# Two queues for the first tile's copies, a new order of the first and last stretch, and joint moments in layer 2

## The edit

- Instance 0's copies are issued by SyncE and ScalarE, and the load of tile 3 comes behind SyncE's share. Three of the copies have semaphores of their own, and dummy matmuls of TensorE are paced by them.
- GpSimd's and VectorE's products of the gate are made a turn later, and so are the column sums and the gate's variance.
- The prologues have a new order; TensorE's now holds part of instance 1's convolution and instance 0's small matmul for the softmax.
- In layer 2 the sum and the sum of squares about zero go into one matmul with two columns; VectorE forms mean and variance of them.
- TensorE makes the convolution of instance 7 in one piece. Its gate product is added on VectorE in halves, in the place of a scaled weight block and matmuls of the gate. GpSimd makes the last step of instance 6.

```diff
+        MOMENTS = slice(VAR.start, VAR.start + 2)
 
         def weights_bank(n):
 
             return zps[0] if n.n == LAST else wps
+
+        def sum_of(n):
+
+            return pre[0] if n.n == LAST else wsum
+
+        def share_bank(n):
+
+            return sps if n.n == LAST else hps
...
+        FIRST_ON_SP = [(0, 0), (1, 0), (2, 0), (3, 0), (0, 1), (1, 1), (0, 3), (1, 3)]
+        FIRST_ON_ACT = [(0, 2), (1, 2), (2, 2), (3, 2), (2, 1), (3, 1)]
+        LAST_ON_ACT = [(2, 3), (3, 3)]
+        PACED = [(2, 0), (3, 0), (0, 1)]
         FIRST_BLOCKS = G * (len(SHIFTS) - 1)
 
+        def copied(n, g, s):
+
+            if n.n == 0 and (g, s) in PACED:
+                return sem(f"paced{PACED.index((g, s))}")
+            return sem(f"rep_last{n.n % REPS}" if s == len(SHIFTS) - 1 else f"rep{n.n % REPS}")
+
 
         def need_first_blocks(eng, n):
 
-            eng.wait_ge(sem(f"rep{n.n % REPS}"), 16 * (n.n // REPS + 1) * FIRST_BLOCKS)
+            if n.n == 0:
+                for i in range(len(PACED)):
+                    eng.wait_ge(sem(f"paced{i}"), 16)
+            on_others = len(PACED) if n.n % REPS == 0 else 0
+            eng.wait_ge(sem(f"rep{n.n % REPS}"), 16 * ((n.n // REPS + 1) * FIRST_BLOCKS - on_others))
...
+                replicate(sp, n, FIRST_ON_SP if n.n == 0 else COPIES)
 
             def store(n):
                 if n.layer == 1:
                     for i, (count, at) in enumerate(n.parts):
-                        sp.wait_ge(sem("fin"), count - TILES)
+                        if n.n == LAST - 1:
+                            sp.wait_ge(sem("fin_pool"), 1)
+                        else:
+                            sp.wait_ge(sem("fin"), count - TILES - (n.n == LAST))
                         sp.dma_start(out[n.tile][:, at], yout[n.tile][:, at]).then_inc(sem(f"store{n.tile}_{i}"), 16)
 
-            run_steps([(load, 1), (load_hw, 0), (load, 2), (load_cat, 0), (load, 3), (replicate_all, 0), (replicate_all, 1)],
+            run_steps([(load, 1), (load_hw, 0), (load, 2), (load_cat, 0), (replicate_all, 0), (load, 3), (replicate_all, 1)],
                       [(replicate_all, 2), (store, -2)],
...
-                need(pool, "pre_c", n - 2)
+                need(pool, "pre_c", n - 1)
...
+            def final(n):
+
+                pool.wait_ge(sem("mty"), n.tile + 1)
+                need(pool, "xnew", n)
+                y = yout[n.tile]
+                g.tensor_scalar(y[:], y[:], 0.5 / GX, mt[:, n.tile:n.tile + 1], ALU.mult, ALU.add).then_inc(sem("fin_pool"), 1)
+
             run_steps([(deviation, 0), (normalise, 0), (half_scale, 0), (deviation, 1), (normalise, 1), (low, 1),
-                       (half_scale, 1), (deviation, 2), (half_scale, 2), (normalise, 2), (low, 2), (gate_columns, 0),
-                       (gate_columns, 1), (totals, 0), (gate_mean, 0), (scale_blocks, 0), (gate_rstd, 0), (scale_bases, 0)],
-                      [(gate_mean, 0), (gate_columns, 1), (deviation, 2), (half_scale, 2), (normalise, 2), (low, 2),
-                       (gate_rstd, 0), (totals, 1)],
-                      [(gate_mean, 0), (gate_rstd, 0)])
+                       (half_scale, 1), (gate_columns, 0), (totals, 0), (deviation, 2), (half_scale, 2), (normalise, 2),
+                       (low, 2), (gate_mean, 0), (scale_blocks, 0), (gate_rstd, 0), (scale_bases, 0)],
+                      [(gate_mean, -1), (gate_rstd, -1), (gate_columns, 0), (deviation, 2), (half_scale, 2), (normalise, 2),
+                       (low, 2), (totals, 0)],
+                      [(gate_mean, -1), (gate_rstd, -1), (gate_columns, 0), (totals, 0), (gate_mean, 0), (gate_rstd, 0),
+                       (final, -1)])
...
+                if n.layer == 1:
+                    a.activation(junk[0][:], x_of(n)[:], ACT.Square, accum_out=sum_sq(n)).then_inc(sem("sqx"), 1)
+                    return
                 need(act, "negm", n)
                 a.activation(junk[0][:], x_of(n)[:], ACT.Square, bias=sm("negm", n),
-                             accum_out=sm("ssq", n)).then_inc(sem("sqx"), 1)
+                             accum_out=sum_sq(n)).then_inc(sem("sqx"), 1)
...
+            def replicate_first(n):
+                replicate(act, n, FIRST_ON_ACT)
+
+            def replicate_last(n):
+                replicate(act, n, LAST_ON_ACT)
...
-            run_steps([(square_x, 0), (high, 0), (square_x, 1), (high, 1), (square_x, 2), (gate_input, 0), (gates, 0),
-                       (softmax_gn_b, 0), (high, 2), (scale_cat, 0), (gate_input, 1), (gates, 1), (gate_input, 2),
-                       (square_x, 3), (slope1, 0), (slope2, 0), (square_gate, 0)],
-                      [(slope2, -1), (gates, 1), (square_gate, 0), (square_x, 2), (exponent, -1),
+            run_steps([(square_x, 0), (high, 0), (square_x, 1), (replicate_first, 0), (high, 1), (replicate_last, 0),
+                       (gate_input, 0), (gates, 0), (softmax_gn_b, 0), (scale_cat, 0), (square_x, 2), (slope1, 0),
+                       (high, 2), (square_x, 3), (slope2, 0), (gate_input, 1), (square_gate, 0), (gates, 1),
+                       (exponent, 0)],
+                      [(slope2, -1), (square_gate, -1), (gates, 0), (square_x, 2), (exponent, -1),
                        (slope1, 0), (constant_terms, -1), (final, -2), (high, 2), (kappa, -1), (tanh_weights, -1),
-                       (gate_input, 2)],
-                      [(slope2, -1), (square_gate, 0), (exponent, -1), (slope1, 0), (constant_terms, -1), (final, -2),
-                       (kappa, -1), (tanh_weights, -1), (half(slope2, 0), 0), (half(slope2, 1), 0), (final, -1),
-                       (exponent, 0), (constant_terms, 0), (kappa, 0), (half(tanh_weights, 0), 0),
+                       (gate_input, 1)],
+                      [(slope2, -1), (square_gate, -1), (gates, 0), (exponent, -1), (slope1, 0), (constant_terms, -1),
+                       (final, -2), (half(slope2, 0), 0), (half(slope2, 1), 0), (square_gate, 0), (exponent, 0),
+                       (constant_terms, 0), (kappa, -1), (tanh_weights, -1), (kappa, 0), (half(tanh_weights, 0), 0),
                        (half(tanh_weights, 1), 0), (half(final, 0), 0), (half(final, 1), 0)])
...
                 need(dve, "var", n)
-                eps = EPS / GX ** 2 if n.layer == 0 else 4 * EPS
-                v.tensor_scalar(sm("veps", n, 2), hps[:, VAR].broadcast_to([P, 2]), eps, None,
+                if n.layer == 0:
+                    v.tensor_scalar(sm("veps", n, 2), hps[:, VAR].broadcast_to([P, 2]), EPS / GX ** 2, None,
+                                    ALU.add).then_inc(sem("veps"), 1)
+                    return
+                mean_scaled, square_scaled = (hps[:, MOMENTS.start + i:MOMENTS.start + i + 1] for i in range(2))
+                need(dve, "gs", n - 4)
+                need(dve, "q", n - 4)
+                v.tensor_scalar(sm("negm", n), mean_scaled, -float(GX ** 2), None, ALU.mult).then_inc(sem("negm"), 1)
+                need(dve, "negm", n)
+                v.scalar_tensor_tensor(sm("var", n), sm("negm", n), mean_scaled, square_scaled, ALU.mult,
+                                       ALU.add).then_inc(sem("var_x"), 1)
+                dve.wait_ge(sem("var_x"), n.tile + 1)
+                v.tensor_scalar(sm("veps", n, 2), sm("var", n).broadcast_to([P, 2]), 0.0, 4 * EPS, ALU.max,
                                 ALU.add).then_inc(sem("veps"), 1)
...
-            def gate_weights(n):
-
-                need(dve, "u", n)
-                v.tensor_scalar(u_blk[:], v_blk[:, n.layer], sm("u", n), None, ALU.mult).then_inc(sem("u_blk"), 1)
...
-            def sum_gate(n):
+            def sum_gate(n, parts=None):
 
                 need(dve, "u", n)
-                need(dve, "pre_c", n)
                 need(dve, "gate", n)
-                need(dve, "w", n - 1)
-                v.scalar_tensor_tensor(wsum[:], gate[n.parity][:], sm("u", n), pre[1][:], ALU.mult,
-                                       ALU.add).then_inc(sem("wsum"), 1)
+                if n.n < LAST:
+                    need(dve, "w", n - 1)
+                for count, at in parts or n.parts:
+                    dve.wait_ge(sem("pre_c"), count)
+                    v.scalar_tensor_tensor(sum_of(n)[:, at], gate[n.parity][:, at], sm("u", n), pre[1][:, at], ALU.mult,
+                                           ALU.add).then_inc(sem("wsum"), 1)
...
-                       (row_sums, 1), (pivot, 1), (low, 0), (moments, 1), (setup_scales, 0), (row_sums, 2), (variance, 1),
-                       (setup_weights, 0), (mean, 2), (column_sums, 0), (setup_vectors, 0),
-                       (variance, 2), (largest_cat, 0), (row_sums, 3), (setup_shares, 0), (column_sums, 1),
-                       (column_sums, 2), (mean, 3), (gate_rows, 0), (prelu1, 0),
-                       (setup_bases, 0), (variance, 3), (gate_rows, 1), (prelu2, 0), (setup_low_blocks, 0)],
```

(124 more changed lines are left out.)

5 lines of the change are left out of this document (removed).

## What the kernel has to compute

```python
def layer(gx, p):                  # gx: groups of 32 channels, 32 x 32 pixels, already normalised
    x_h, x_w = mean(gx, w), mean(gx, h)
    x_h, x_w = split(w_hw @ concat(x_h, x_w) + b_hw)
    gate = gx * sigmoid(x_h) * sigmoid(x_w)
    x1 = (gate - mean(gate)) * rsqrt(var(gate) + 1e-5) * gn_w + gn_b
    br1 = prelu(conv3x3(gx, w_b1) + b_b1) + gx
    br2 = prelu(conv3x3(gx, w_b2, dilation=2) + b_b2) + gx
    x2 = w_cat @ concat(br1, br2) + b_cat
    x11, x21 = softmax(mean(x1)), softmax(mean(x2))
    weights = x11 . x2 + x21 . x1                 # sums over the channels of a group
    return gx * sigmoid(weights)

x = x + layer(group_norm(x), L0)   # 4 x 1024 x 32 x 32, 32 groups of 32 channels
x = x + layer(group_norm(x), L1)
```

## The kernel as it stood

| | before |
|---|---|
| time, median of 2 runs | 145.33 us (145.22 to 145.44) |
| profiled execution, its own time | 145.47 us |
| its span on the slowest core | 143.3 us |
| TensorE matmuls busy | 124.3 us (87%) |
| VectorE busy | 113.0 us (79%) |
| GpSimd busy | 95.3 us (67%) |
| ScalarE busy | 81.1 us (57%) |
| DMA queue of the loads, copies and stores | 22.47 MB, 66.2% of 16 engines |

### Profiler output for the unedited kernel

How to read it: one execution, slowest core, us unless ns; L and a number is a source line. 1 busy time by engine, 2 the same in 40 slices (tenths; PEclk the granted TensorE clock), 3 DMA queues, 4 the chain that set the end, 5 groups by cost and what they waited for, 6 DMA issues and landing times.

```text
span 143.3 us, 3872 instructions; the slowest of 8 cores (142.0 to 143.3 us)
## 1 busy us (share of the span) xinstructions
PE 124.3 (87%) x1442; PEld 65.4 (46%) x1442; DVE 113.0 (79%) x224; ACT 81.1 (57%) x149; POOL 95.3 (67%) x173
## 2 busy tenths in 40 slices
PE   0139996999996989999999999999999999799850
PEld 0129996455542445434544544453444444244420
DVE  0679999649936999998999999999997956736830
ACT  5342358070718738655955695576746635655562
POOL 7760779873989986997699689959986953200000
PEclk9999999999999999999999999999999999999996
DMA  3997999998989046967982979379759960030303
GB/s 133 204 292 233 193 212 182 205 216 172 219 185 210 13 112 153 215 138 173 213 186 58 209 180 205 77 168 213 161 131 207 218 208 0 0 151 0 146 0 146
DMA packets 12130, 22.71 MB, mean 158 GB/s; under 512 B 2256, under 2 KB 4560, under 8 KB 12112
## 3 DMA queue, kind: packets, MB, share of 16 engines
q1 hardware_dynamic: 12112, 22.47, 66.2%
HBM read 2.96 MB, written 2.10 MB: 35 GB/s over the span
## 4 chain that ended last, share of the span: by engine, by line
PE 58%; DVE 11%; DMA 9%; SPq 6%; ACT 5%; issue 5%; POOL 3%; DVEq 0%; POOLq 0%; ACTq 0%
PE zps L950 37%; PE wps L1038 8%; DMA xin<-x_in 5%; SPq L299 5%; PE wps L1027 5%; DMA rep<-hl 4%; ACT slope L559 2%; PE hps L974 2%; DVE pre L860 2%; DVE pre L806 2%; PE hps L1015 1%; DVE xs L751 1%; PE sps L1005 1%; PE hps L989 1%; PE hps L997 1%
## 5 line engine op out<-in xcount | busy, mean ns | idle before, releaser
L950 PE MATMUL zps<-rep,whi 128*32 128x512 f16 (+1 forms) x768 | 64.6, 385 | 1.5 <-DMA rep<-hl 1.5
L950 PE MATMUL zps<-rep,wlo 128*32 128x512 f16 (+1 forms) x384 | 37.9, 383 | 0.0
L950 PEld LDWEIGHTS zps<-rep,whi 128*32 128x32 f16 (+1 forms) x768 | 20.5, 96 | 28.5 <-issue 7.9
L559 ACT ACTIVATE slope<-zps,slope_b,par 128x1024 f32<-128x1024 f32 (+1 forms) x17 | 19.5, 1148 | 14.0 <-PE zps L950 14.0
L806 DVE SCALAR_TENSOR_TENSOR pre<-zps,bias,slope 128x1024 f32<-128x1024 f32 (+1 forms) x17 | 20.7, 1216 | 5.8 <-ACT slope L559 5.7
L423 POOL TENSOR_TENSOR gate<-gx,colp 128x1024 f32<-128x1024 f32 x8 | 19.0, 2370 | 7.3 <-DVE pre L860 7.1
L828 DVE SCALAR_TENSOR_TENSOR gate<-thw,gate 128x1024 f32<-128x1024 f32 x8 | 15.6, 1954 | 0.0
L378 POOL TENSOR_TENSOR small<-small,nums 128x2 f32<-128x2 f32 x8 | 10.6, 1322 | 7.6 <-DVE small L788 7.6
L398 POOL TENSOR_TENSOR hl<-gx,hl 128x1024 f16<-128x1024 f32 x7 | 14.5, 2067 | 0.7 <-ACT hl L524 0.2
L1038 PE MATMUL wps<-wsum,v_blk 128*128 128x512 f32 x28 | 13.7, 613 | 0.0
L950 PEld LDWEIGHTS zps<-rep,wlo 128*32 128x32 f16 (+1 forms) x384 | 10.3, 96 | 7.4
(11 more groups left out here) (155 smaller groups left out, 215.2 us busy)
## 6 DMA issues: line engine op xcount, KB each, us to landing
rep<-hl SPq DMA_DIRECT2D x64, 136.0 KB, 3.1
rep<-hl SPq DMA_DIRECT2D x32, 131.8 KB, 2.5
rep<-hl SPq DMA_DIRECT2D x32, 127.5 KB, 3.0
xin<-x_in SPq DMA_DIRECT2D x3, 512.0 KB, 9.7
out<-xin SPq DMA_DIRECT2D x3, 512.0 KB, 3.1
xin<-x_in SPq DMA_DIRECT2D x2, 256.0 KB, 3.5
w_cat<-cat_in SPq DMA_DIRECT2D x1, 512.0 KB, 10.6
out<-xin SPq DMA_DIRECT2D x2, 256.0 KB, 2.1
```

The source lines that it names most:

```text
L559: a.activation(slope[k][:, at], zps[k][:, at], ACT.Identity, bias=col("slope_b", la, k), scale=vec[f"a_b{k + 1}"][la]).then_inc(sem(f"slop ...
L950: ins = t.matmul(zps[k][g * CG:(g + 1) * CG, half * HALF:(half + 1) * HALF], w[0:used, la, k, d, :], rows, start=(d == 0 and p == 0), stop ...
```

## Timing with the edit

New time over old: 1.0346, so slower.

| | before | after |
|---|---|---|
| time, median | 145.80 us (10 runs) | 151.34 us (11 runs) |
| ratio, 95% interval | | 1.0346 (1.0298 to 1.0393): slower |
| span, slowest core | 143.3 us | 149.9 us |
| spans of all cores | 142.0 to 143.3 us | 145.5 to 149.9 us |
| TensorE, VectorE, GpSimd busy | 124.3, 113.0, 95.3 us | 129.2, 119.2, 98.6 us |

The account below looks back on a forecast made before the run. TensorE, never idle in the steady stretch, and VectorE close behind were taken as the bound. Gains of 4 + 1 + 0.5 + 2 = 7.5 us, less 1 us for VectorE falling behind, gave 6.5 us: 138.8 us, range 135.8 to 142.3.

Parts of the forecast that it names:

- The step on the steady stretch: Layer 2: four mean matmuls go, 1.2 us; VectorE gets one small operation per tile, its slack holding the gain near 1 us.
- a possible gain of 0.5 us: Early wait: the gate's later turn and the new first order may save part of it, 0.5 us.
- The step on the front: Front: two queues issue the twelve copies, ending near 17 us; first convolution at about 21.5 us, 4 us earlier.
- The second half: Front: the second tile's copies leave the queue earlier as well, so most of the 4 us should last.
- the strongest way to a loss: First convolution: fewer dummy matmuls, clock falls, 10 us at half speed, DMA full; about 148 us; slower by over 2%: 0.04.
- The term for the end: End: last convolution ends near 126 instead of 131.5 us, VectorE becomes the limit; 2 of the 5.5 us counted.

## Afterwards

### Why the prediction was wrong

The forecast was 138.8 us, 6.5 us faster; the kernel took 151.34 us, 3.5% slower. Two stretches that were to win time lost it. A turn below is the time from the weights matmul of one instance to that of the next.

**Main cause: the gate's later turn holds VectorE inside the loop that sets each turn.** GpSimd's gate product (2.36 us) used to begin right behind VectorE's sum of the two branches (`sum_second`). Now it stands behind the gate's variance of the instance before, for which GpSimd waits on ScalarE, and begins 0.7 us later against that sum. VectorE then reaches `veps`, two elements per partition, in the midst of it and is held until it ends: 1.17 us, where the one of before, with its source in PSUM, took 0.15. The loop through VectorE, TensorE and ScalarE becomes 13.96 us, where the kernel before took 13.3 to 13.4. Two kernels that differed in the gate's turn alone, both with the queues, the joint moments and the new last stretch but the old first order, took 153.43 and 150.88 us, with turns of 13.96 and 13.24 us and the held instruction at 1.18 and 0.45 us; from the sixth weights matmul to the end they took 28.8 to 31.5 and 27.4 to 28.1 us. That the softmax waits for the gate's variance is not the cause: that was ready 3 us before the softmax began. With the held instruction split into two of one element, these took 0.22 us together, but the hold passed to the next large instructions and the turns took 13.7 and 14.3 us: the place of the product sets the price, and not the one instruction. In the first turn the hold reached 2.08 us (core 1). "SBUF — State Buffer" of the Trainium skill (section "Who interferes with whom") says that VectorE contends with GpSimd for a shared pair of ports when it runs in a two-port mode, or when it has two inputs in SBUF and GpSimd reads SBUF; in a two-port mode the one that issues second blocks fully. The traces fit this: 1.17 us both for the `scalar_tensor_tensor` with two SBUF inputs and for the `tensor_scalar`, whose mode no view shows, while instructions of one element took 0.15 us beside the same product.

**The step on the steady stretch failed.** The prediction counted four mean matmuls less, 1.2 us, and "one small operation" more on VectorE against half a microsecond of slack, for a gain of 1 us. The matmuls did go, but the small operation was priced at its own length and not at the length with GpSimd's product beside it. The four turns from the second to the sixth weights matmul lost 2.3 us (52.9 to 55.2 on core 0). With the joint moments alone in the kernel before, a turn was 13.24 us and the time the same (146.33 against 146.46 us), so even this part's 1 us did not come. The gate's turn was put down, with the new first order, as a possible gain of 0.5 us; it was the largest loss.

**The step on the front failed in both of its halves.** The first was that two queues start the first convolution 4 us earlier, with the issuing done near 17 us. It started 0.8 us earlier on core 0. Issuing the twelve copies took some 6.3 us with two queues instead of 7.8 with one, as one issue took up to 1.44 us with both queues issuing and 0.6 to 0.7 with one, and ended at 18.8 us on core 2; the DMA engines were full either way (a share of 0.92 to 1.08 at 15 to 21 us before, 0.96 to 1.04 after). What holds an issue up is not shown. The wait for the copies was also read on the one core where it was longest, 1.52 us; on six of the eight cores TensorE did not wait for them at all. The second half was "the second tile's copies leave the queue earlier as well". They did not: ScalarE issued copies of tile 0 until 18.60 us before it made the high part of tile 1, so SyncE could not issue them before 22.13, about when it did before (16 copies of 0.64 us from 12.14), and they landed at 36.62. TensorE, early by then, stood 1.8 us, and the clock was at half for 13.7 us on the core that sets the time. With tile 3's load put ahead of the copies again no core was left at half clock for more than 6.9 us there, and the kernel took 149.13 us. The fall of the clock was named as the strongest way to a loss, but for the first convolution, which kept its full clock; it came at the second. Nor was it the whole cause: with dummy matmuls in the wait the clock stayed full there, fell later on five cores, and the kernel took 151.32 us.

**The term for the end was right in kind, and the gate's turn took most of it.** The last convolution ended some 4.5 us earlier against the weights matmul of instance 5, where 5.5 was said, and VectorE became the limit, as said. Of the 2 us foreseen, 0.3 (core 2) to 1.2 (core 0) came; the difference between these cores goes with 3.4 us at half clock in the last stretch, which six of the eight cores had. With the gate's turn put back, beside the same last stretch, 2.0 to 2.7 us came (27.4 to 28.1 us instead of 30.1).

**What adds up, and what stays open.** By the medians the loss is 5.5 us, by the ratio 5.0. The gate's turn (2.55 us) and the place of tile 3's load (ratio 1.0212 against 1.0346, 2.0 us) make 4.5 of it, if they add; they were measured in different surroundings, and on different chips. In the pair of kernels the later turn cost some 4 us behind the second weights matmul and came 3.7 us earlier to it (66.3 and 62.6 us, medians over the cores), so 2.55 us is a net. The 2.0 us and more that every core loses up to the second weights matmul are not divided further: the chain of core 1 there runs over the late load of tile 3, a setup instruction of VectorE held 1.9 us, and the 2 us hold of the first turn. Whether the two queues win anything with a load order of their own was not tried; with the first order of before and the late load they lost (the first weights matmul at 49.6 to 54.6 us instead of 45.2 to 46.4).

### What to carry to other kernels

When an operation of GpSimd is moved, look at what VectorE does during it in its new place: the cost is that of the hold on the loop, not of the instruction that is held, and taking one instruction out of the way hands the hold to the next. A queue on a computing engine costs that engine's next work the time of issue (6.1 us for six copies here); follow that work to whoever waits for it before the gain is counted. Before a wait is counted as won, look for it on every core and not only on the slowest. A load moved behind other transfers should be checked against the first in-order instruction that needs it, on every engine.

### What the runs showed that was not expected

- VectorE's `veps` of 128x2 with all operands in SBUF took 1.17 us beside GpSimd's product, in `tensor_scalar` and in `scalar_tensor_tensor` form alike; two instructions of 128x1 took 0.22 us together. The kernel before had such holds too: its gate product on VectorE took 2.4 us beside GpSimd's `low`, and 1.22 alone.
- With two queues issuing, one copy took up to 1.44 us to issue, where each of the first twelve took 0.6 to 0.7 with one queue: twelve copies left in 6.3 instead of 7.8 us.
- The same program had very different clocks on its cores: after a wait of 1.8 us at 35 us, the granted clock was half for 13.7 us on core 2, for 3.4 us on core 6, and not at all on core 1, which stood 1.5 us. Core 2 came to the second weights matmul at 64.9 us; the two cores that kept the full clock there came at 61.7 and 62.3, those with 3.4 us at half at 61.4 to 62.6. So the short falls cost nothing that shows, and the long one 2 to 3 us.
- In the last stretch, 3.4 us at half clock made the weights matmul of instance 6 take 2.98 us instead of 1.96 on core 2.
